# A fourth pair of raw weight places, and a new order of weight splits in the opening of a state-space layer

### Which function is being tuned?

```python
xn = _layernorm(x)
proj = jnp.einsum('bsd,ed->bse', xn, in_proj_w)       # gate 8192 | channels 8192 + B, C 1024 each | dt 128
hBC = silu(causal_conv1d(proj[..., INTER:INTER + CONV_DIM], conv_w) + conv_b)     # 4 taps
dt = jnp.clip(softplus(proj[..., -H:] + dt_bias), 0.0, 100.0)
A_cum = jnp.cumsum(dt * -jnp.exp(A_log), axis=-1)     # in chunks of 128 rows
Y = Y_diag(C, B, exp(segsum), hs * dt) + Y_off(C, states, exp(A_cum)) + hs * D
g = Y * silu(gate)
s = (g * rsqrt(mean(g * g over a group) + eps) * norm_w) @ out_proj_w.T
f = (silu(xn @ W_gate.T) * (xn @ W_up.T)) @ W_down.T
return x + s * silu(f)
```

### What was edited?

The raw tiles get four pairs of places in place of three. ScalarE's splits of the second slot are made at other points of its program: three tiles instead of one between the copy of dt's product and the first tap, one between the two exponential steps, C's tile before the logarithm, and the tile in 2 right behind the logarithm. The order of the tiles stays. C's silu on VectorE follows the first of the later taps where s is under 9 (the first group), and the last of them elsewhere, as before (`K - 2` is 2, the last value of `j`).

```diff
-RAW_PAIRS = 3
+RAW_PAIRS = 4
...
+            second_slot = [POS[w] for w in slot_weights(1)]
...
                 act.activation(e_z, e_z, ACT.Exp, scale=-1.0).then_inc(pro_act, 1)
+                split_high(second_slot[4])
                 act.wait_ge(pro_act, 3)
                 act.activation(u_z, e_z, ACT.Identity, bias=1.0).then_inc(pro_act, 1)
                 read_job(0, 1)
...
                 act.activation(dt, u_z, ACT.Ln).then_inc(pro_act, 1)
-                split_high(POS[("c", 0)])
+                split_high(POS[("in", 2)])
...
-                    second_slot = [POS[w] for w in slot_weights(1)]
                     split_high(second_slot[0])
                     act.wait_ge(dt_mm, 1)
                     act.activation(e_z, proj[1][:, :], ACT.Copy).then_inc(dt_out, 1)
-                    split_high(second_slot[1])
+                    for j in second_slot[1:4]:
+                        split_high(j)
                     act.wait_ge(params, 4)
                     first_tap(0)
                     exponentials()
-                    for j in second_slot[2:5]:
-                        split_high(j)
+                    split_high(second_slot[5])
                     logarithms()
-                    for w in slot_weights(2):
-                        split_high(POS[w])
...
-                c_silu(s)
+                    if j == (0 if s < SG else K - 2):
+                        c_silu(s)
```

### What did one profiled run look like?

How to read it: one execution, slowest core, us unless ns; L and a number is a source line. 1 busy time by engine, 2 the same in 40 slices (tenths; PEclk the granted TensorE clock), 3 DMA queues, 4 the chain that set the end, 5 groups by cost and what they waited for, 6 DMA issues and landing times.

```text
span 745.8 us, 13139 instructions; the slowest of 8 cores (741.6 to 745.8 us)
## 1 busy us (share of the span) xinstructions
PE 730.2 (98%) x3752; PEld 611.6 (82%) x3752; DVE 630.2 (85%) x712; ACT 454.9 (61%) x703; POOL 564.3 (76%) x385
## 2 busy tenths in 40 slices
PE   8989899999999999999999999999999999999998
PEld 7768788788888888888888888888888888888874
DVE  5788888898898888888898888888898888888865
ACT  3765757476646676476746676467646676567630
POOL 2677677568983899668993899668993899658970
PEclk9999999999999999999999999999999999999999
DMA  6525423212330233212240233312240233322360
GB/s 165 170 75 177 146 88 107 92 58 85 108 147 29 85 115 128 98 58 86 92 163 29 85 114 109 120 56 79 92 170 29 86 103 97 144 95 82 105 208 18
DMA packets 20949, 76.31 MB, mean 102 GB/s; under 512 B 2704, under 2 KB 3344, under 8 KB 19600
## 3 DMA queue, kind: packets, MB, share of 16 engines
q1 hardware_dynamic: 19008, 65.98, 26.7%
q10 hardware_dynamic: 1872, 9.50, 3.3%
HBM read 75.15 MB, written 0.33 MB: 101 GB/s over the span
## 4 chain that ended last, share of the span: by engine, by line
PE 83%; DVE 5%; DMA 3%; issue 3%; ACT 2%; POOL 2%; ACTq 0%; DVEq 0%; SPq 0%; POOLq 0%
PE proj L1163 46%; PE bank L1152 10%; PE bank L1258 10%; PE flip L1316 7%; PE bank L1266 3%; DMA raw<-weights 2%; PE flip L1318 2%; PE proj L1178 2%; POOL w_lo L447 1%; PE bank L1163 1%; DVE u L1007 1%; ACT w_hi L551 1%; PE bank L1271 1%; DMA u<-x 1%; PE proj L1303 1%
## 5 line engine op out<-in xcount | busy, mean ns | idle before, releaser
L447 POOL TENSOR_TENSOR w_lo<-raw,w_hi 128x512 fp32r<-128x512 f32 x219 | 324.4, 1510 | 51.7 <-ACT w_hi L551 51.7
L1007 DVE SCALAR_TENSOR_TENSOR u<-proj,cv,u 128x1021 f32<-128x1021 f32 (+2 forms) x216 | 276.1, 1278 | 18.3 <-ACT u L614 2.2
L486 POOL TENSOR_TENSOR xw_lo<-xw,xw_hi 128x896 fp32r<-128x896 f32 x63 | 134.7, 2138 | 86.3 <-ACT xw_hi L678 86.3
L1163 PE MATMUL proj<-xn_hi,w_lo 128*128 128x512 f32 x568 | 156.3, 397 | 3.5 <-POOL w_lo L447 2.7
L1163 PE MATMUL proj<-xn_lo,w_hi 128*128 128x512 f32 x568 | 152.8, 391 | 0.0
L1163 PE MATMUL proj<-xn_hi,w_hi 128*128 128x512 f32 x568 | 152.4, 390 | 0.0
L551 ACT ACTIVATE w_hi<-raw 128x512 fp32r<-128x512 f32 x225 | 127.9, 621 | 38.8 <-DMA raw<-weights 36.4
L685 ACT ACTIVATE th<-u 128x1024 f32<-128x1024 f32 x72 | 76.1, 1057 | 111.7 <-DVE u L1007 111.7
L1015 DVE SCALAR_TENSOR_TENSOR u<-th,u 128x1024 f32<-128x1024 f32 x72 | 129.5, 1799 | 8.8 <-ACT th L685 8.8
L1163 PEld LDWEIGHTS proj<-xn_lo,w_hi 128*128 128x128 f32 x568 | 107.2, 189 | 22.9
L1163 PEld LDWEIGHTS proj<-xn_hi,w_hi 128*128 128x128 f32 x568 | 106.7, 188 | 22.4
(11 more groups left out here) (191 smaller groups left out, 865.8 us busy)
## 6 DMA issues: line engine op xcount, KB each, us to landing
raw<-weights SPq DMA_DIRECT2D x115, 512.0 KB, 3.7
cum_rows<-cum_heads ACTq DMA_DIRECT2D x8, 1024.0 KB, 7.7
cum_rows<-weights_out SPq DMA_DIRECT2D x2, 1024.0 KB, 6.6
u<-weights SPq DMA_DIRECT2D x2, 512.0 KB, 5.9
u<-x SPq DMA_DIRECT2D x2, 256.0 KB, 5.7
u<-x ACTq DMA_DIRECT2D x2, 256.0 KB, 6.0
th<-weights SPq DMA_DIRECT2D x1, 512.0 KB, 5.1
th<-x ACTq DMA_DIRECT2D x1, 256.0 KB, 9.5
```

Of the source, the lines that this page charges most:

```text
L447: pool.tensor_tensor(w_lo[:, j % RING, :], raw[:, j % (2 * RAW_PAIRS), :], w_hi[:, j % RING, :].bitcast(F32), ALU.subtract).then_inc(lo_po ...
L486: pool.tensor_tensor(xw_lo[:, :, c:c + P], xw[:, t % 2, :].rearrange("p (z c) -> p z c", c=P), xw_hi[:, :, c:c + P].bitcast(F32), ALU.subt ...
L1007: dve.scalar_tensor_tensor(out=u[n % 2][:, back:S], in0=proj[n % 2][:, 0:S - back], scalar=cv[:, 5 * n + j:5 * n + j + 1], in1=u[n % 2][:, ...
L1163: last = mm(d, a[:, k, :], v[:, k, cols], start=(j == 0 and k == 0), stop=(j == 2 and k == KT - 1))
```

### How long did it take before?

| | |
|---|---|
| median of 3 runs | 748.08 us |
| profiled execution: time, span | 747.71 us, 745.8 us |
| spans of the cores | 741.6 to 745.8 us |
| PE busy | 730.2 us (98%) |
| DVE busy | 630.2 us (85%) |
| POOL busy | 564.3 us (76%) |
| ACT busy | 454.9 us (61%) |
| ACT's splits (L551) | 225, 621 ns each; 38.8 us idle before them, 36.4 of it until raw weights |
| POOL's splits (L447) | 219, 1510 ns each; 51.7 us idle before them, until ACT's split |

### Faster or slower?

The kernel now needs 0.82% less time.

The kernel after takes 741.79 us (741.51 to 743.54, 4 runs) against 748.2 us before: ratio 0.9918, 95% interval 0.9896 to 0.994, so 6.1 us at the ratio, 6.4 us between the medians. The profiled executions have spans of 739.7 and 745.8 us. Of the 6.1 us between them, 3.3 are idle time of TensorE and 2.8 its busy time (PE 727.4 against 730.2 us), with the same 3752 products; POOL has 564.2 against 564.3 us.

What follows compares the result with a forecast made beforehand. TensorE was taken to bound the kernel, with gains only where it stands still; 3.5 + 0.5 to 1.5 + up to 1, about 5 us off 748.2, gave 743.1 us, range 740.3 to 746.3.

Steps and rivals of the forecast that it cites:

- The stall between 40 and 48 us: Opening: TensorE's gaps come from GpSimd's late low halves; with these ready in time, about 3.5 us go.
- The clock's share of it: Between 40 and 48 us: TensorE's work behind the gaps runs at a lowered clock, another 1.4 us lost.
- 3 to 5 us off the turning of the first tile: TensorE's first tile turning at 56.44 us, behind logarithm, step sizes, sums and exponential, comes 3 to 5 us earlier.
- VectorE's 2.28 us operations: VectorE operations running beside GpSimd's splits should become shorter when those splits are done earlier; no separate size.
- The early tap of C's silu adds little: Before the first turning: the exponential into fac ends almost together with C's silu, so advancing the silu gains little.
- Earlier transfers: Small waits near 87, 97 and 718 us: earlier raw transfers may save up to 1 us.
- The way to the other side: Raw tiles for two advanced splits land late, first tap and step-size chain wait some 3 us: 751 us; slower 0.05.
- the term for the step sizes: Opening: the logarithm starts about 0.5 us earlier and the step-size chain follows; 0.5 to 1.5 us in the sum.

Runs made afterwards that it cites:

- the filled kernel: Kernel before plus identity transposes in TensorE's idle time, 12 ahead of C's product, 6 ahead of the tile in 2's; 747.13 us, ratio 0.9982.

### Why was the prediction right, and which of its terms were not?

The forecast was 743.1 us, faster, with 740.3 to 746.3 as its range; the kernel takes 741.79 us (ratio 0.9918, 0.9896 to 0.994).

**The main cause, as forecast, is that a stall of TensorE in the opening is gone; how much of it becomes time depends on the two other parts of the change.** The stall lay between 40 and 48 us, in waits for GpSimd's low halves and at a falling clock, and the new order of ScalarE's splits removes it. Kernels are compared behind one common point, TensorE's turning of dt near 28 us. Counted from there, TensorE's sums over the step sizes start at 20.0 instead of 24.4 us and the turning of the first channel tile at 24.7 instead of 29.0 us in the median core, and 4.8 of the 6.4 us between the kernels are there at the end of the median core.

Two things have to be ready for that turning, and the later one decides. One is an exponential on ScalarE, which follows TensorE's sums: with no other wait the turning stands 4.7 us behind their start, 29.0 in the median core before. The other is C's silu on VectorE: where it came last, the turning started at 28.4 us with the old order of splits and at 26.0 with the new one and four pairs of raw places. So of a stall of 4.4 us only 0.6 could be had as long as the silu stayed. That is what two other kernels show, the one before with 18 transposes of the identity put into TensorE's idle time and, on the five cores where its clock held, the one with four pairs of places alone: the sums started at 22.4 and the turning at 28.4. With three pairs the new order also has ScalarE wait for raw weights, 2.6 to 3.0 us in the slowest core, and everything behind its first tap comes later.

With one of the three parts taken back, the time rises by 3.4 us (old order, ratio 0.9963), 3.2 us (three pairs, 0.9961) or 1.7 us (late silu, 0.9941). These add up to 8.3 us, more than the whole 6.1; and alone, the order gives nothing clear of noise (1.0006, 0.9983 to 1.0029) and the places 1.6 us (0.9978). The whole change's own ratio is known to 1.6 us either way and enters each of the three differences, so the sum alone would not prove that the parts depend on each other; the starts behind the common point do. The early silu alone was not run; from the starts in the kernel before, an estimate is that it would move the turning only on the two cores that waited for it, by 0.1 us or less.

**The stall between 40 and 48 us, put at 3.5 us: right.** GpSimd's hole of 2.98 us is gone, its low halves were ready when TensorE asked, and the sums over the step sizes start at 48.44 instead of 51.73 us in the slowest cores, which is 3.6 us earlier counted from the turning of dt (24.4 to 20.0 in the median core).

**The clock's share of it, put at 1.4 us: right as a cost, wrong as something to be had by itself.** In the kernel before with those transposes, the granted clock stayed at 1.00 and the sums started 2.0 us earlier in the median core, and 1.3 us earlier than in the slowest core without them, but the turning moved only from 29.0 to 28.4 us, since C's silu on VectorE came next; the kernel took 747.13 us, ratio 0.9982. The Trainium skill, page "TensorE: Matmul & The Clock Gate", section "What's actually happening", says that the gate has two levels, 1.2 and 2.4 GHz, set by how busy the array has been; the trace agrees, with a mean of 0.50 between 44 and 48 us on several cores (all at 1.2 GHz) and 1.00 where the idle time was filled.

**3 to 5 us off the turning of the first tile: the total is right,** 3.6 us in the slowest core and 4.3 in the median one, **but the path to it failed.** The forecast had the turning behind the logarithm and the step sizes, which were to come 0.5 us earlier and add 0.5 to 1.5 us to the 3.5. In the slowest cores the logarithm did come 0.7 us earlier (9.86 us behind the turning of dt before, 9.15 after), and it added nothing: the step sizes had been ready 2.9 us before TensorE reached them, and the turning moved by the same 3.6 us as the sums did.

**VectorE's 2.28 us operations were to become shorter beside an idle GpSimd: half right.** GpSimd's low halves ended at 41.33 us. The operation behind that, the last of the softplus chain, took 1.23 us instead of 2.10. Of the two that took 2.28 us before, one took 1.50 and the other 2.19, as both still began while the low halves were made. An operation ahead of the logarithm, at 35.72, became longer, 2.22 us instead of 1.21, since GpSimd now works where it idled. This made the new 0.31 us wait of TensorE at 38.80. The Trainium skill, page "SBUF — State Buffer", section "Who interferes with whom", says that a VectorE instruction with two SBUF inputs contends with a GpSimd instruction that reads SBUF; the trace agrees: 1.23 us alone, 1.50 to 2.28 us beside one.

**"The early tap of C's silu adds little, as the exponential into fac ends almost together with it": this step failed.** The near tie holds for the kernel before only (exponential at 56.17, silu at 56.29 us). Once TensorE and the exponential come earlier, the silu is the last to arrive: with it put back alone TensorE waited 2.52 us instead of 1.26, the first turning started 1.2 us later, on four of the eight cores the clock fell and the turning took up to 3.54 us instead of 2.02, and the kernel stood 1.7 us above the full change. The step priced a condition at the old arrival times of its neighbours.

**Earlier transfers, put at up to 1 us: mis-sized, it was about 3 us in the slowest core.** In the last core before, the stretch from the product behind the first turning to the first product of the bank job `past` (at 106 us before, 101 us after) took 48.1 us against 46.2 after, with waits of 1.05, 1.25 and 0.75 us near 83, 87 and 97 us where 0.42 and 0.93 are left; and the end behind the main loop took 50.8 against 49.7 us, as a wait of 0.87 us for raw weights near 718 us is gone. With three pairs of places these stretches differ from core to core (45.8 to 49.0 and 49.6 to 50.8 us, over all kernels with three pairs); with four they are 45.7 to 46.2 and 49.6 to 49.9 on every core. The time is that of the slowest core, so the fourth pair pays by removing that spread: the ends of the eight cores, behind the turning of dt, lay 3.3 us apart before and 0.4 after.

**The way to the other side, late raw tiles that hold up ScalarE's first tap and make it 751 us: the mechanism is real where the places are missing, its price is not.** With three pairs, new order and early silu ScalarE stood 2.56 us for raw weights and the first tap came 1.5 us later, and the kernel still took 745.42 us; with four pairs it did not happen.

The forecast had added up terms where the later of two paths decides. Its sum of 5 us came near the 6.1 partly by luck: the term for the step sizes gave 0 instead of 0.5 to 1.5 us, the term for the transfers 3 instead of up to 1, and the silu that was to add little was needed for the rest.

### What carries over to other kernels?

Where several inputs of one operation arrive within a microsecond of each other, price a part of a change at the arrival times that the other parts will leave, not at those of the old trace; a condition that ties now can be the bound when its neighbours have moved, and each part tried alone can look worthless (a ratio of 1.0006 for the new order of splits here). Look at every core, as the time is the slowest one's: a further buffer can leave the median core alone (715.8 and 716.0 us with the fourth pair alone) and still pay by bringing the last core nearer (717.8 and 716.1 us). Before pricing a chain, look whether its consumer found it ready: here the step sizes lay ready for 2.9 us, so making them earlier was worth nothing. And idle time of TensorE costs its length, and now and then the clock behind it.

### What did the runs show of the hardware that was not expected?

The same idle time did not always cost the clock. C's product waited 1.3 us for its low halves on every core of the kernel before, of the one with four pairs of places alone and of the one with places and early silu; the granted clock behind that fell on 8, 3 and 8 of the 8 cores. The product of the tile in 2 waited another 0.7 us where C's product had run at the full clock, and less or not at all where that had already slowed down. A wait of 2.5 us at the first turning brought the clock down on 4 of 8 cores with places and order, on 6 of 8 with the order alone, on all 5 that had this wait with places alone, and on 1 of 8 in the filled kernel; with order and silu it fell on one core behind waits of 0.5 and 1.3 us, and on none of the seven others, which had much the same waits. Where it fell, the first turning, 2.02 us elsewhere, took 2.46 to 3.75 us. What decides between cores with equal waits stays open; no run here was made for it. The Trainium skill, page "TensorE: Matmul & The Clock Gate", section "What's actually happening", says that the chip's activity window runs freely and does not start with the kernel, which would let equal waits end differently; no run here shows it.
